# SAGE3: the register load ahead of the statistics, a later clear of the ring's margin, and bias tables placed in the first blocks

### What does this kernel compute?

```python
h = jnp.maximum(_layernorm(x, axis=-1), 0.0)
x = x + _L0_gnn_ref(h, edge_index, ...)        # SAGE1, SAGE2, SAGE3
h = jnp.maximum(_layernorm(x, axis=-1), 0.0)
x = x + _L1_gnn_ref(h, ...)                    # GCN1, GCN2, GCN3

def _sage_layer(x, src, dst, Wl, bl, Wr):
    ssum = segment_sum(x[src], dst)
    mean = ssum / clip(deg, 1.0)[:, None]
    return mean @ Wl + bl + x @ Wr             # relu behind SAGE1 and SAGE2
```

### What was edited?

1. In SAGE3 VectorE's stage list is turned and re-ordered: load_starts of a block now stands directly behind l_residual and ahead of l_scale, l_statistics and l_shift. The rest keeps its order (every lead is one greater, as the list begins at another place of the cycle).
2. In SAGE3 the clear of the margin is a stage of its own behind the one-hots. Its wait for the fold is its own; add_first waits for the fold at ring place 5 in place of the wait for the clear at place 3. Other layers clear where they did.
3. In all SAGE layers place_bias is issued behind the load of block 10 (17 in SAGE3), in the first steps, and no longer behind the store of block 191.

```diff
                 def load(t, k, r, b, u):
                     sp.wait_ge(s["turned"], before("turned", ph, t, k))
                     sp.dma_start(x_rows[k][:, :], rows(H_IN[ph], b)).then_inc(s["x_loaded"][k], 16)
+                    if ph in SAGES and isinstance(b, int) and b == (17 if ph == SAGE3 else 10):
+                        place_bias(ph)
 ...
                 def store(t, k, r, b, u):
                     store_rows(ph, t, k, r, b)
-                    if ph in SAGES and isinstance(b, int) and b == BLOCKS - 5:
-                        place_bias(ph)
 ...
                     dve.wait_ge(s["added"], done("added", ph, t_prev, k_prev))
-                    if r == BEHIND + 1 and not (isinstance(b, int) and b < RING):
+                    if ph == SAGE3 and r == RING - AHEAD and not (isinstance(b, int) and b < RING):
+                        dve.wait_ge(s_fold, folds_done(t, 1))
+                    if ph != SAGE3 and r == BEHIND + 1 and not (isinstance(b, int) and b < RING):
                         dve.wait_ge(s_fold, folds_done(t, 2))
                     ring_add(k, r, 0).then_inc(s_ring, 1)
 ...
                     dve.tensor_tensor(first, first, margin, ALU.add).then_inc(s_fold, 1)
+                    if ph != SAGE3:
+                        clear_margin(t, k, r, b, u)
+
+                def clear_margin(t, k, r, b, u):
+                    if r != BEHIND or isinstance(b, int) and b < RING:
+                        return
                     dve.wait_ge(s_fold, folds_done(t, 1))
-                    dve.memset(margin, 0.0).then_inc(s_fold, 1)
+                    dve.memset(ring[:, :, RINGP:RINGP + WP], 0.0).then_inc(s_fold, 1)
 ...
                 if ph == SAGE3:
-                    stages = [(7, load_starts), (6, fold_margin), (7, add_first), (1, l_differ), (9, onehots), (1, l_square), (7, add_second),
-                              (1, l_add(0)), (3, l_combine), (1, l_add(1)), (0, l_invert), (2, l_residual), (0, l_scale), (2, l_statistics),
-                              (0, l_shift)]
+                    stages = [(8, load_starts), (0, l_scale), (2, l_statistics), (0, l_shift), (7, fold_margin), (8, add_first),
+                              (2, l_differ), (10, onehots), (7, clear_margin), (2, l_square), (8, add_second), (2, l_add(0)),
+                              (4, l_combine), (2, l_add(1)), (1, l_invert), (3, l_residual)]
```

### Where does the old version spend its time?

One profiled execution on the slowest core, in us unless ns is written; L12 is line 12 of the kernel. 1 busy time (PEld: TensorE's weight loads), 2 busy tenths in 40 slices (PEclk: granted clock), 3 DMA queues, 4 the chain that ended last, 5 costly groups with the idle time before them and its releaser, 6 DMA issues.

```text
span 4522.1 us, 133429 instructions
## 1 busy us (share of the span) xinstructions
PE 3844.9 (85%) x25907; PEld 3135.2 (69%) x25907; DVE 3872.1 (86%) x10321; ACT 3357.3 (74%) x9803; POOL 2625.3 (58%) x2478
## 2 busy tenths in 40 slices
PE   0056667999998999999999999699998999888888
PEld 0011115999998999987777777577777777777776
DVE  7999998888887888888889999588886888699998
ACT  0046667999997999977889888677776777666666
POOL 2000003666665666657667776577777777677776
PEclk9975557999999999999999999899999999999999
DMA  2046666666665666658989898788877888799998
GB/s 67 0 156 219 219 220 192 205 204 205 204 195 182 206 205 205 206 180 258 286 272 293 285 289 281 222 252 250 250 236 231 250 251 248 224 311 320 323 320 289
DMA packets 594775, 1041.48 MB, mean 230 GB/s; under 512 B 127956, under 2 KB 129684, under 8 KB 594699
## 3 DMA queue, kind: packets, MB, share of 16 engines
q1 hardware_dynamic: 518283, 883.84, 58.2%
q0 software_dynamic: 76416, 156.83, 15.1%
HBM read 628.11 MB, written 412.67 MB: 230 GB/s over the span
## 4 chain that ended last, share of the span: by engine, by line
PE 34%; DVE 24%; issue 18%; DMA 8%; DVEq 7%; POOL 5%; ACT 3%; SPq 1%; ACTq 1%; POOLq 0%
PE bank L1567 11%; PE bank L1574 7%; POOL slot_rows L635 4%; DMA slot_rows<-h_b,idx_four 4%; DVE bn L1192 4%; PE bank L1599 4%; DMA slot_rows<-h_a,idx_four 3%; DVE ring L1316 3%; PE bank L1581 3%; PE bank L1582 3%; DVE xt_sb L1056 2%; DVEq L1291 2%; DVE part L1173 2%; DVE onehot L1279 2%; PE bank L1570 2%
## 5 line engine op out<-in xcount | busy, mean ns | idle before, releaser
L635 POOL DMA_INDIRECT slot_rows<-h_a,idx_four x1176 | 1205.7, 1025 | 1167.8 <-issue 1136.7
L635 POOL DMA_INDIRECT slot_rows<-h_b,idx_four x1176 | 1235.4, 1051 | 534.0 <-issue 490.2
L1316 DVE TENSOR_TENSOR ring<-ring,bank 128x368 f32 x2352 | 1254.6, 533 | 273.0 <-PE bank L1582 158.9
L1279 DVE TENSOR_SCALAR onehot<-cst,slot_place 128x368 fp32r<-128x368 f32 x2352 | 900.3, 424 | 0.3 <-DVE wb L1130 0.2
L1599 PE MATMUL bank<-cst,x_rows 128*128 128x128 f32 x4704 | 721.9, 278 | 74.6 <-DMA x_rows<-h_b 52.5
L693 ACT ACTIVATE part<-bank,inv_deg 128x128 f32<-128x128 f32 x2352 | 678.3, 379 | 125.6 <-PE bank L1574 116.3
L754 ACT COPY ring<-bank 128x512 f32<-128x512 f32 x1176 | 717.2, 610 | 35.8 <-PE bank L1599 35.8
L1581 PE MATMUL bank<-onehot,slot_hi 128*128 128x368 f32 x1960 | 732.8, 374 | 10.4 <-issue 5.6
L1567 PEld LDWEIGHTS bank<-w_l,ring 128*128 128x128 f32 x4704 | 594.3, 192 | 137.1 <-issue 74.5
L1567 PE MATMUL bank<-w_g,ring 128*128 128x128 f32 x4704 | 684.2, 289 | 0.0
L1567 PE MATMUL bank<-w_l,ring 128*128 128x128 f32 x4704 | 637.2, 279 | 44.5 <-DVE ring L1328 36.9
(11 more groups left out here) (176 smaller groups left out, 4615.7 us busy)
## 6 DMA issues: line engine op xcount, KB each, us to landing
h_a<-result SPq DMA_DIRECT2D x588, 256.0 KB
x_rows<-h_a SPq DMA_DIRECT2D x588, 256.0 KB
h_b<-result SPq DMA_DIRECT2D x588, 256.0 KB
x_rows<-h_b SPq DMA_DIRECT2D x588, 256.0 KB
res_rows<-x SPq DMA_DIRECT2D x198, 256.0 KB
res_rows<-residual SPq DMA_DIRECT2D x196, 256.0 KB
out<-result SPq DMA_DIRECT2D x195, 256.0 KB
keys<-x SPq DMA_DIRECT2D x192, 256.0 KB, 3.4
```

Source lines behind the costliest of these rows:

```text
L635: pool.indirect_dma_start(slot_rows[k][:, j, :], None, H_IN[ph][:, :], bass.IndirectOffsetOnAxis(ap=idx_four[r // UN][:, k * PAIR + j:k * ...
L1279: last_op = dve.tensor_scalar(onehot[k][:, j, :], place_iota, slot_place[:, bass.ds(b * PAIR + j, 1)], None, ALU.is_equal)
L1316: return dve.tensor_tensor(at, at, slot_banks(ph, k)[j][:, 0:WIN].rearrange("d (i p) -> d i p", i=RPP), ALU.add)
```

### How long did it take before?

| what | value |
|---|---|
| profiled execution | 4523.99 us, span 4522.1 us |
| TensorE (PE) busy | 3844.9 us, 85% |
| VectorE (DVE) busy | 3872.1 us, 86% |
| ScalarE (ACT) busy | 3357.3 us, 74% |
| 2080 to 2780 us (inside SAGE3, 700 us) | PE busy 657.07, DVE 628.58, DMA share 0.90, clock 0.99 |
| 2860 to 2900 us (start of GCN1) | PE busy 29.18, DVE 21.56 |
| register load of load_starts (L1291), median | 307 ns on VectorE's sequencer |
| TensorE's slot sums of three successive blocks near the end of SAGE3 start at | 2799.53, 2803.21, 2806.89 us |
| TensorE idle between its last work of SAGE3 and its first of GCN1 | 33.50 us, until 2866.23 us |
| ScalarE's last row results of SAGE3 (L712) | 2841.30 to 2847.54 us |

### What happened to the run time?

Change in run time: -1.1%.

Six runs of the changed kernel gave a median of 4468.34 us (4464.51 to 4470.82), six of the kernel before beside them 4521.07 us (4506.67 to 4527.07). The ratio is 0.9886, with a 95% interval of 0.9871 to 0.9901: 52.7 us less. The profiled execution took 4467.52 us, its span is 4465.7 us, against 4522.1 us before. In the new file the ring's add is on L1318 (was L1316), the fold on L1330 (L1328), the clear on L1338 (L1330), the slot sums on L1591 (L1583) and TensorE's product with the ring, which waits for the fold, on L1575 (L1567). L754 is ScalarE's copy of turned rows into the ring.

A forecast was written before the change was run, and what follows sets the result against it. VectorE was taken to set SAGE3's pace, with TensorE's 3.68 us a block and DMA close behind. 24 + 11 + 2 - 6 = 31 us saved, 4519.6 - 31 = about 4488 us, range 4465 to 4514 us.

The forecast's parts named there:

- VectorE sets SAGE3's pace: SAGE3: VectorE is busy 628.58 of 700 us and otherwise idles mostly before add_first, 45.4 us for issue.
- the load is late in even blocks: SAGE3's even blocks: bn_stats wait for VectorE's own residual, so the load comes late; the add starts 0.66 us after they end.
- a 0.3 us load and its register step: SAGE3: issued under the 0.69 us residual, they leave the gap, about 0.35 us in each of 98 even blocks, 34 us.
- The discount: SAGE3's steady blocks: TensorE's 3.68 us floor and DMA share 0.90 stand close behind 3.95 us, so 24 of 40 us count.
- the later clear gives up to 6.7 us: SAGE3, VectorE: clearing the margin later gives up to the 6.7 us of waits behind the clear.
- the late copies at the end of SAGE3: SAGE3's end: SyncE spends 8.26 + 7.72 us on copies before the last four stores; about 11 us of the gap go.
- the early copies cost 5 us in SAGE3's first blocks: SAGE3's first blocks: 16 us of issuing hold up SyncE's loads and stores; 5 us charged.
- four loaded buffers: SAGE3's first blocks: four loaded row buffers cover most of the 16 us of issuing the early copies.
- SAGE1 and SAGE2 win 2 us and lose 1: SAGE1 and SAGE2: 12 copies precede stores not ready yet, perhaps 1 us each won; early copies cost 1 us there.

### Why was the prediction right, and why its sum was short?

The main cause of the 52.7 us (4521.07 to 4468.34 us) is the place of VectorE's register load in SAGE3: a load that the ring's add needs stood behind statistics that wait for VectorE's own residual. With VectorE's stage list turned in the same way in both kernels and the clear at its old place, moving the load ahead of the statistics took 183 blocks of SAGE3 from 735.9 to 694.6 us, 41.3 us. (The copies' place differs between these two as well; it is worth nothing in this stretch, 695.5 against 695.7 us.) The whole change took the same blocks from 739.3 to 695.7 us, which is 43.6 of the 56.4 us between the two profiled spans. The second cause is the bias and root copies, moved from the end of each SAGE layer into its first steps; with them put back the kernel took 8 to 9 us more (4476.67 us).

The forecast was 4488 us, 31 us saved. The direction and the place of the stall held; the measured time lies near the fast end of its range of 4465 to 4514 us, since one term was much too small.

- That VectorE sets SAGE3's pace, by its idle time in front of the ring's add: right. That wait "for issue" fell from 43.8 to 0.4 us in 640 us. It is not a measure of the gain, though: 14.5 of the 43.8 us stood behind the branch at the loop's end and not behind statistics, and turning the stage list alone took these away and made the 183 blocks only 3.4 us shorter.
- That the load is late in even blocks, whose statistics wait for VectorE's own residual: right. Before, all 78 even blocks' loads in 640 us started 0.1 us behind the start of the statistics. With only the even blocks' loads moved, the 183 blocks took 695.4 us; with only the odd ones', 718.6 us. The odd half is not without effect, which the prediction had left out, and why it has one is open.
- That a 0.3 us load and its register step, started there, leave the gap of 0.66 us behind the statistics, and that the move is worth about 0.35 us in each even block: the price is near, the reason for it is wrong. In that block the load took 944 ns; a load of 0.3 us from the same start would have ended 0.46 us before the statistics did, and with the 0.48 us that lay between the load's end and the add, the add would have followed the statistics at once. The 18 even blocks with loads under 400 ns indeed had no issue wait. The late start costs something only together with a long load (median 704 ns in even blocks). So it is luck that 0.35 us is close to what was found: 29.3 us of issue wait over 78 even blocks, 0.38 us each, and 0.43 us less from the start of combine to the ring's first add (2.66 to 2.23 us).
- That only 24 of 40 us would be kept, as TensorE's 3.68 us a block and a DMA share of 0.90 stand close behind 3.95 us a block: this is the term that was mis-sized. It measured 43.6 us. The block took 4.04 us before and 3.80 after, still above 3.68; and even from 3.95 the full 40 us over 196 blocks would have led to 3.75. The discount had no row behind it. The DMA share rose to 0.95, and GpSimd's waits for input rows rose from 3.8 to 47.1 us in 640 us, but no wait of VectorE named GpSimd there.
- That the later clear gives up to 6.7 us: with the load late it gave 9.5 us; with the load early, nothing (694.6 us with the old clear, 695.7 with the late one).
- That the late copies at the end of SAGE3 cost 11 us: right in kind, 13.6 us measured (TensorE's gap 33.50 to 19.91 us). SyncE issued them ahead of the last four stores, whose rows were ready before it was done. The 11 us count to where the first of these stores was issued; the issue of the last one ended 13.3 us behind the last rows.
- That the early copies cost 5 us in SAGE3's first blocks: 6.2 us in the profiled pair, 6 to 8 us over the kernels that have them early. What waits there is mostly the residual's input row behind the copies, 11.5 us late at GpSimd, and less TensorE's input rows, for which the prediction counted on four loaded buffers (3.8 us).
- That SAGE1 and SAGE2 win 2 us and lose 1: TensorE's gap ahead of SAGE2 went from 10.57 to 7.42 us, and it is 7.4 to 7.6 us in every kernel with early copies. Ahead of SAGE3 nothing was won: TensorE waits 7.55 us for VectorE's node norms in both kernels. The profiled pair shows 5.2 us less up to the end of SAGE2, but that sum varies by as much between kernels with the same code there.

The sum of 31 us is thus short by 19.6 us in the steady blocks, 16 of them the discount. Of the other terms the end of SAGE3 was 2.7 us too low, the early copies 1.2 us too low, and SAGE1 and SAGE2 some 2 to 4 us too low. Not settled is how much of the remaining 3.80 us a block belongs to whom. VectorE waits for TensorE and ScalarE (13.1 and 9.8 us in 640), TensorE, busy 614 of the 640 us, waits 25.8 us for the fold once in eight blocks, and no run took either away.

### What carries over to other kernels?

Here a register load behind work that waits for the engine's own result started only when that wait was over. Put such a load ahead of the waiting instruction, where the sequencer has time to spare, and look at where each load starts and how long it takes in the stage in question: the median over the whole kernel, 307 ns, hid a median of 704 ns in the blocks that counted. Where one engine sets the pace and the next floor is still under the time per block, take nothing off its gain without a row that says so. But test which part of its idle time is worth time: 14.5 us of issue wait behind the loop's branch brought only 3.4 us, and two fixes that fill the same idle time don't add up (41.3 us and 9.5 us alone, 40.2 together). Small copies on a queue that issues in program order belong where nothing that follows them is due soon; moving them to the start of a layer still has a price, here some 6 of the 14 us won at the end of SAGE3.

### What did the runs show of the hardware?

- The register load has no fixed length. In 640 us of SAGE3 before the change its shortest, median and longest were 301, 503 and 1323 ns. All even blocks' loads started at the same point of the statistics and still took from 304 to 1323 ns, so the statistics alone do not set the length; no run shows what does. The Trainium skill, page "DMA: Bandwidth & Descriptors", section "Latency and other measured facts", gives a floor of about 600 ns for a tensor_load; the trace does not agree, with 301 ns as the shortest here, so for this load the measurement decides.
- The load and its register steps are done by the sequencer. Before the change its load started up to 1.2 us ahead of the statistics in odd blocks, and in all 78 even blocks, whose statistics wait for VectorE's own residual, 0.10 to 0.12 us behind their start. The Trainium skill, page "Perfetto Trace Analysis", section "Sequencer Loop", says that the sequencer reads one instruction after the other, pushes an engine instruction into a queue and starts executing a control instruction itself; the trace agrees in one odd block, whose load started at 2408.6 us, 1.0 us ahead of the bn_stats that precede it in the program.
- The same code of the three GCN layers took between 1649.9 and 1658.9 us in eight profiled executions. Totals that differ by less than such an amount tell little of a change elsewhere; the stretch in which the change acts repeated far better (694.6, 695.4, 695.5 and 695.7 us in the four kernels whose even loads are early).
